# Perceiver attention: from pairs of heads with padded projections to units of four heads on row and column tiles

### What does this kernel compute?

```python
h = jnp.concatenate([x, latents], axis=1)
q = (latents @ q_w + q_b).reshape(b, k_len, NH, DH)
kv = (h @ kv_w + kv_b).reshape(b, p + k_len, NH, DH, 2)
kmat, v = (kv[..., 0], kv[..., 1])
attn = jnp.einsum('bkhd,bnhd->bhkn', q, kmat) / DH
attn = jnp.where(full_mask[:, None, None, :], attn, -jnp.inf)
attn = jax.nn.softmax(attn.astype(jnp.float32), axis=-1).astype(q.dtype)
attn_out = jnp.einsum('bhkn,bnhd->bkhd', attn, v).reshape(b, k_len, H)
attn_out = attn_out @ out_w + out_b + residual
```

### What was edited?

The layer is written anew in four units of four heads. The q and k projections lose the zero columns (two blocks of 128 rows in place of four), so that 32 rows hold two heads; for each of the two there is a q in which the other's 16 rows are zeroed by a column `keep`. A score product uses 32 rows of the array, and neighbouring products use different row tiles and different PSUM banks. The mask bias is added by a product of one row in fp32r for each pair of heads. GpSimd multiplies the probabilities by the inverse sums ahead of the transposes; before, VectorE divided the result. In the value product the values stand still, 32 columns for a head (16 of them zero), on four column tiles, and the transposed probabilities are streamed; the result is already transposed, so the transposes ahead of the output projection are gone. The residual is loaded a second time and added to the bias by GpSimd. There is one bank for all projections instead of two, and four banks for scores instead of two. The weights of the output projection are reordered to suit.

Lines that are new or stay are shown, without those that are taken out:

```diff
...
+    NU, W = 4, 32
...
+        q, k, v = sb("q", [P, 2, 2, KT, P]), sb("k", [P, 2, KT, NK]), sb("v", [P, 2, 2, H, W])
+        prob, probT = sb("prob", [P, 2, 2, 2, NK]), sb("probT", [P, 2, 2, 2, 2, P])
+        negmax, rowsum, rinv = (sb(n, [P, NU, 2, 2]) for n in ("negmax", "rowsum", "rinv"))
...
+        J = st.enter_context(nc.psum_tensor("l2_J", [P, 512], F32))
+        S = [st.enter_context(nc.psum_tensor(f"l2_S{i}", [P, 2, NK], F32)) for i in range(4)]
...
+            def project_k(b):
+                pe.wait_ge(turned_used, per_batch(b, 1, 1))
+                for m in range(KT):
                     for kt in range(KT):
+                        last = pe.matmul(J[:, m * NK:(m + 1) * NK], w["kw"][:, kt, m * P:(m + 1) * P], allT[:, kt, :], start=(kt == 0), stop=(kt == KT - 1))
+                last.then_inc(k_ready, 1)
+
+            def project_q(b):
+                pe.wait_ge(k_used, per_batch(b, 1, 1))
+                for m in range(KT):
                     for kt in range(KT):
+                        last = pe.matmul(J[:, m * P:(m + 1) * P], w["qw"][:, kt, m * P:(m + 1) * P], allT[:, kt, P:NK], start=(kt == 0), stop=(kt == KT - 1))
+                last.then_inc(q_ready, 1)
+
...
+            def scores(b, u):
+                m, gp, p = u // 2, u % 2, parity(b)
+                if u == 0:
+                    pe.wait_ge(q_used, per_batch(b, 1, 1))
+                    pe.wait_ge(mask_set, per_batch(b, 1, 1))
+                pe.wait_ge(exp_done, per_batch(b, 2 * NU, 2 * u + 2))
+                for odd in range(2):
+                    for i in range(2):
+                        r = slice((2 * gp + i) * W, (2 * gp + i + 1) * W)
+                        pe.matmul(S[2 * gp + i][:, odd, :], q[r, p, odd, m, :], k[r, p, m, :], start=(odd == 0), stop=False, skip_group_check=True)
                 for i in range(2):
+                    r = slice((2 * gp + i) * W, (2 * gp + i) * W + 1)
+                    bias = mask_bias[r, p, :].unsqueeze(1).broadcast_to([1, 2, P])
+                    pe.matmul(S[2 * gp + i][:, :, 0:P], ones[r, :], bias, start=False, stop=True, skip_group_check=True).then_inc(scores_ready, 1)
+
+            def turn(b, u):
                 for i in range(2):
+                    pe.wait_ge(prob_ready, per_batch(b, 2 * NU, 2 * u + i + 1))
+                    pe.wait_ge(probT_ready[i], per_batch(b, NU, u + 1))
+                    for odd in range(2):
+                        for t in range(2):
+                            last = pe.transpose(T[i][:, odd, t, :], prob[:, u % 2, i, odd, t * P:(t + 1) * P], ident[:])
+                    last.then_inc(t_ready, 1)
+
+            def attend(b, u):
+                a, half = u // 2, u % 2
+                if u == 0:
+                    pe.wait_ge(v_used, per_batch(b, 1, 2))
                     pe.wait_ge(att_ready, per_batch(b, 1, 1))
                 for i in range(2):
+                    pe.wait_ge(probT_ready[i], per_batch(b, NU, u + 2))
+                for t in range(2):
+                    for j in range(4):
+                        last = pe.matmul(A[W * j:W * j + W, a * P:(a + 1) * P], v[:, parity(b), t, NU * u + j, :], probT[:, u % 2, j // 2, j % 2, t, :],
+                                         start=(half == 0 and t == 0), stop=(half == 1 and t == 1))
                 last.then_inc(pv_done, 1)
 
             def step(old, b, new):
+                for u in range(NU):
                     if b is not None:
+                        scores(b, u)
+                    if new is not None and u < 3:
+                        (turn_inputs, project_k, project_q)[u](new)
+                    if old is not None and u == 3:
+                        project_out(old, new)
+                    if u >= 1 and b is not None:
+                        turn(b, u - 1)
+                    if u == 0 and old is not None:
+                        turn(old, NU - 1)
+                    if new is not None and u == 3:
+                        project_v(new)
+                    if u < 2 and old is not None:
+                        attend(old, u + 2)
+                    if u >= 2 and b is not None:
+                        attend(b, u - 2)
 
...
+            def take_q(b):
+                dve.wait_ge(q_ready, per_batch(b, 1, 1))
+                for odd in range(2):
+                    last = dve.scalar_tensor_tensor(q[:, parity(b), odd], J[:, 0:E].rearrange("p (m t) -> p m t", m=KT), w["keep"][:, odd:odd + 1],
+                                                    qb2[:, odd, :].unsqueeze(2).broadcast_to([P, KT, P]), ALU.mult, ALU.add)
+                last.then_inc(q_used, 1)
+
+            def take_v(b):
+                dve.wait_ge(v_ready, per_batch(b, 1, 1))
+                for half in range(2):
+                    def part(ap):
+                        return ap.rearrange("p (s h j d) -> p s h j d", s=4, h=2, j=4)[:, :, half]
+                    to = v[:, parity(b)].rearrange("p t (a h j) d -> p (t a) h j d", a=2, h=2)[:, :, half, :, D * half:D * half + D]
+                    last = dve.tensor_tensor(to, part(J[:]), part(vb2[:].rearrange("p t e -> p (t e)")), ALU.add)
+                last.then_inc(v_used, 1)
+
+            def unit_max(b, u):
+                for i in range(2):
+                    dve.wait_ge(scores_ready, per_batch(b, 2 * NU, 2 * u + i + 1))
+                    dve.tensor_reduce(negmax[:, u, i, :], S[2 * (u % 2) + i][:], X_AXIS, ALU.max, negate=True).then_inc(max_ready, 1)
+
+            def invert(b, u, i):
+                dve.wait_ge(exp_done, per_batch(b, 2 * NU, 2 * u + i + 5))
+                dve.reciprocal(rinv[:, u, i, :], rowsum[:, u, i, :]).then_inc(rinv_ready, 1)
+
+            def take_turned(b, u):
+                dve.wait_ge(t_ready, per_batch(b, 2 * NU, 2 * u + 5))
+                dve.wait_ge(pv_done, per_batch(b, NU, u + 1))
+                dve.tensor_copy(probT[:, u % 2, 0], T[0][:]).then_inc(probT_ready[0], 1)
+
...
             def step(old, b, new):
+                for u in range(NU):
                     if b is not None:
+                        unit_max(b, u)
+                        invert(b, u, 0)
+                    if u == 3 and old is not None:
+                        take_out(old)
+                    if new is not None and u == 1:
+                        take_k(new)
+                    if new is not None and u == 2:
+                        take_q(new)
+                    if u == 0 and old is not None:
+                        take_turned(old, NU - 1)
+                    if u >= 1 and b is not None:
+                        take_turned(b, u - 1)
+                    if b is not None:
+                        invert(b, u, 1)
+                    if new is not None and u == 3:
+                        take_v(new)
 
...
+            def probabilities(b, u):
+                for i in range(2):
+                    pool.wait_ge(rinv_ready, per_batch(b, 2 * NU, 2 * u + i + 1))
+                    pr = prob[:, u % 2, i]
+                    pool.tensor_tensor(pr, pr, rinv[:, u, i, :].unsqueeze(2).broadcast_to([P, 2, NK]), ALU.mult).then_inc(prob_ready, 1)
+
...
+            def exponentials(b, u, i):
+                act.wait_ge(max_ready, per_batch(b, 2 * NU, 2 * u + i + 1))
+                if i == 0:
+                    act.wait_ge(t_ready, per_batch(b, 2 * NU, 2 * u + 2))
+                for odd in range(2):
+                    last = act.activation(prob[:, u % 2, i, odd, :], S[2 * (u % 2) + i][:, odd, :], ACT.Exp, bias=negmax[:, u, i, odd:odd + 1],
+                                          accum_out=rowsum[:, u, i, odd:odd + 1])
                 last.then_inc(exp_done, 1)
 
             def step(old, b, new):
+                for u in range(NU):
+                    if u == 2 and old is not None:
+                        take_attended(old)
                     if b is not None:
+                        exponentials(b, u, 0)
+                    if new is not None and u == 0:
+                        take_inputs(new)
+                    if b is not None:
+                        exponentials(b, u, 1)
+                    if u == 0 and old is not None:
+                        take_turned(old, NU - 1)
+                    if u >= 1 and b is not None:
+                        take_turned(b, u - 1)
 
...
+    keep = np.zeros((2, P), np.float32)
+    for odd in range(2):
+        keep[odd, np.arange(P) // 16 % 2 == odd] = 1.0 / 16
...
```

More of the change, by code:

```diff
@@ L1211, in _, with perceiver_attention @@
             rotate(act, NB, step)
-def perceiver_attention(nc, NB, w, consts, src, kv_in, mask, row16_in, dst, prefetch):
+def perceiver_attention(nc, NB, w, consts, src, kv_in, mask, dst, prefetch):
     H, D, NK = 16, 16, 2 * P
[L1223 to L1238, removed]
+    NU, W = 4, 32
+    ident = consts["ident"]
     with ExitStack() as st:
@@ L1247, in sem @@
             return sems.new("l2_" + name)
-        lat, ctx, resid = sb("lat", [P, E]), sb("ctx", [P, E]), sb("resid", [P, 2, E])
```

(206 more changed lines are left out.)

116 lines of the change are left out of this document (16 added, 100 removed).

### What does the profiler show before the change?

The page is one execution under the profiler, slowest core; times in us unless marked ns, Lnnn a source line. Parts: engine busy times, 40 slices in busy tenths (PEclk is TensorE's granted clock), DMA queues, the critical chain, the costliest instruction groups (busy, mean ns, idle before and its releaser), DMA issues. The chain is left out here.

```text
span 3184.5 us, 51710 instructions
## 1 busy us (share of the span) xinstructions
PE 2906.1 (91%) x18392; PEld 2392.3 (75%) x18392; DVE 1604.1 (50%) x3104; ACT 1302.4 (41%) x3946; POOL 776.7 (24%) x750
## 2 busy tenths in 40 slices
PE   5777767999999999889999987999999999999969
PEld 3565555777777777678888855889998898999846
DVE  5888883544545454444555422644444544444431
ACT  1222213555555555424444412544444444444411
POOL 2333332444444444300000000322222232221100
PEclk9889788999999999989999988999999999999989
DMA  6212211000000000000000012100000000000020
GB/s 203 52 46 57 59 40 60 6 11 5 10 9 7 9 7 8 6 13 15 13 15 15 8 63 92 53 8 27 14 14 21 8 28 14 14 14 1 21 83 30
DMA packets 65210, 93.82 MB, mean 29 GB/s; under 512 B 8706, under 2 KB 50450, under 8 KB 64019
## 3 DMA queue, kind: packets, MB, share of 16 engines
q1 hardware_dynamic: 63588, 81.27, 8.6%
q0 software_dynamic: 1456, 10.49, 0.8%
HBM read 77.06 MB, written 14.68 MB: 29 GB/s over the span
## 5 line engine op out<-in xcount | busy, mean ns | idle before, releaser
L1121 POOL TENSOR_TENSOR l_prob<-l_prob,l_rinv 128x512 f32<-128x512 f32 x256 | 263.7, 1041 | 455.9 <-DVE l_rinv L1054 455.9
L1174 ACT ACTIVATE l_prob<-l_S,l_negmax 128x256 f32<-128x256 f32 x512 | 236.5, 473 | 127.2 <-DVE l_negmax L1050 121.8
L2305 ACT ACTIVATE l_k<-l_J,columns 128x512 f32<-128x512 f32 x128 | 88.2, 689 | 354.3 <-PE l_J L1906 354.0
L932 PE MATMUL l_J<-l_z,region 128*128 128x128 f32 x1024 | 212.3, 289 | 9.8 <-DMA l_u<-ctx_dram 9.8
L2172 DVE TENSOR_TENSOR l_att_lo<-l_C,l_att_hi 128x512 fp32r<-128x512 f32 x128 | 88.5, 692 | 261.5 <-ACT l_att_hi L2326 261.5
L2319 ACT ACTIVATE l_prob<-l_S,l_negmax 128x129 f32<-128x129 f32 x512 | 182.1, 368 | 88.7 <-DVE l_negmax L2157 81.1
L1520 ACT ACTIVATE l_prob<-l_S,l_negmax 128x256 f32<-128x256 f32 x256 | 119.2, 471 | 195.8 <-DVE l_negmax L1474 195.8
L933 PE MATMUL l_J<-l_u,region 128*128 128x128 f32 x1024 | 199.2, 276 | 0.0
L1060 DVE COPY l_probT<-l_T 128x512 f32<-128x512 f32 x128 | 88.6, 692 | 213.7 <-PE l_C L972 206.3
L2152 DVE TENSOR_SCALAR l_q<-l_J,l_bqs 128x512 f32<-128x512 f32 x128 | 95.7, 748 | 163.6 <-PE l_J L1906 163.6
L1050 DVE TENSOR_REDUCE l_negmax<-l_S 128x2 f32<-128x512 f32 x256 | 164.9, 686 | 25.1 <-PE l_S L947 18.7
(11 more groups left out here) (282 smaller groups left out, 7760.8 us busy)
## 6 DMA issues: line engine op xcount, KB each, us to landing
region<-v_dram SPq DMA_DIRECT2D x32, 512.0 KB, 5.0
hidden<-l_out SPq DMA_DIRECT2D x32, 128.0 KB, 1.7
region<-l_wq_dram POOLq DMA_DIRECT2D x2, 1536.0 KB, 10.9
region<-l_wi_dram POOLq DMA_DIRECT2D x2, 1536.0 KB, 14.3
l_x<-x_dram SPq DMA_DIRECT2D x8, 256.0 KB
v_dram<-l_v SPq DMA_DIRECT2D x16, 128.0 KB, 1.9
l_x_again<-x_dram SPq DMA_DIRECT2D x8, 256.0 KB
hidden<-l_out SPq DMA_DIRECT2D x8, 256.0 KB, 5.7
```

The costliest lines, as they stand in the source:

```text
L932: pe.matmul(o, w["wq"][s][:, f0:f0 + P], z[:, p, s * P:(s + 1) * P], start=True, stop=False)
L1121: pool.tensor_tensor(pr, pr, rinv[:, n, :].unsqueeze(2).broadcast_to([P, 2, L]), ALU.mult).then_inc(prob_ready, 1)
L1174: last = act.activation(prob[:, n % 4, it, :], S[n % 2][:, it, :], ACT.Exp, bias=negmax[:, n, it:it + 1], accum_out=rowsum[:, n, it:it + 1])
```

### How long did it take before?

| what | value |
|---|---|
| time before, median of 3 runs | 3184.81 us (3182.1 to 3185.13) |
| the profiled execution's own time | 3186.26 us |
| its span | 3184.5 us, mean granted TensorE clock 0.956 |
| TensorE busy, whole span | 2906.1 us (91%) |
| the changed layer | from about 1365 to about 1835 us of the span |
| ScalarE exponential of one head, 128x256 (line 1520) | 471 ns, and 198 ns for reading the sum |
| VectorE maximum of two heads, 128x512 (line 1474) | 692 ns |
| VectorE copy of a transposed pair, 128x512 (line 1441) | 689 ns |
| GpSimd product of 128x512 by a broadcast column, in the layer before (line 1121) | 1041 ns |

### What did the forecast say?

TensorE was taken to bound the layer: 16 to 18 us of work a batch, coupled with the other chain about 18.3 in place of 28.36. Over 16 batches that saves 160 us: 3025 us, between 2990 and 3070.

### Did it help?

Change in run time: -5.6%.

The changed kernel takes 3006.45 us (median of 4 runs, 3003.47 to 3012.41) against 3184.97 us before (3182.1 to 3185.58). The ratio is 0.9444, 95% interval 0.9427 to 0.946: 178.5 us less. The profiled execution of the changed kernel took 3012.41 us.

A forecast was written before the change was run, and what follows sets the result against it.

The forecast's parts named there:

- TensorE is the bound, at full clock: In the changed layer, TensorE sets the pace: busy 39.84 of 40 us at full granted clock before the change.
- The way in which the kernel could have become slower: New waits idle TensorE, halving its clock in this layer: 16 us become 32 a batch, about 3245 us; no chance given.
- products on different tiles take less time together: In the layer before, four value products on two column tiles took 1.01 us, against 1.72 for full-width ones.
- The scores: Score products on TensorE: two row tiles should bring them from 6.9 to about 3.5 us a batch.
- the values at 2 to 4: Value products on TensorE: four column tiles with 128 streamed columns should take 2 to 4 us a batch.
- TensorE's work was put at 16 to 18 us a batch: TensorE's work a batch in the changed layer, after the savings and the added one-row products: 16 to 18 us.
- The values before: Value products of the old kernel: about 0.96 us a pair, 7 us a batch, set by weight loads.
- The eight one-row mask products: New mask products on TensorE, about 1 us a batch, while four short mask products go.
- the step from there to about 18.3 us a batch: Other engines' chain, 3.4 us a unit, 16 a batch with copies, coupled with TensorE: about 18.3 us a batch.
- 16 equal batches of 10 us: Whole layer: each batch 10 us less than before, over 16 batches 160 us saved.

### Why was the prediction right, and where it was off?

The main cause: TensorE's own work set the pace of the layer before the change and sets it after, and that work shrank from 28.36 to 17.2 us a batch (17.86 with a wait of 0.68). The kernel went from 3184.97 to 3006.45 us, 178.5 us less, and TensorE's total busy time fell by 179.5 us. Three parts carry it, and for each a run that undid it alone shows its worth: with the scores put back on all 128 rows of the array the kernel took 3071.36 us (64.9 more), with all values on one column tile 3083.85 us (77.4 more), with the projections of q and k computed twice 3047.32 us (40.9 more). Their sum, 183.2 us, is close to the whole gain; it is not exactly a division of it, since these runs do not restore the old phases: the values on one tile cost 7.4 us a batch and the scores on all rows 7.7, where the kernel before needed 6.69 and 7.17.

Right: that TensorE is the bound, at full clock. It was busy 39.84 of 40 us before and 38.57 of 40 after, both at a granted clock of 1.00, which is the higher of its two levels, 2.4 GHz. The way in which the kernel could have become slower, a clock at half because TensorE idles between units, did not come: the only wait of TensorE recorded in a steady batch is 0.6 to 0.7 us long.

Right: that products on different tiles take less time together, read from another layer of the same kernel, where four products on two column tiles took 1.01 us. The scores were put at 3.5 us a batch and took 3.11; the values at 2 to 4 and took 2.42. The Trainium skill, page "TensorEngine Tiling (Array Packing)", section "Tiling Modes", says that different tiles can load weights and multiply in parallel, and its section "Overview" gives up to 4x for a dimension of 32 or less. The runs agree as far as this shape goes: the same sixteen recorded value products took 1.86 us on one column tile and 0.57 us on four, 3.3 times as long. For row tiles no run shows it apart from the smaller number of rows: the scores of a unit took 0.78 us on two tiles of 32 rows and 1.92 on all 128. The section "Performance Considerations" of this page of the Trainium skill names the swap of the standing and the streamed operand together with column tiling. Here the swap without the tiles would not have paid, with 7.4 us against 6.69.

Right in sum, off in single terms: TensorE's work was put at 16 to 18 us a batch and is 17.86 less the 0.68 us of a wait, 17.2. The values before were put at 7 us a batch from 0.96 us a pair, which would be 7.7; 0.96 is a recorded duration, and from start to start a pair takes 0.84, 6.69 a batch. The eight one-row mask products were put at about 1 us and take 1.61, no less than the four mask products that they replace (1.64).

Half wrong, though the time lay in the range: the step from there to about 18.3 us a batch, by which the chain of maximum, exponentials, inversion and GpSimd's product would come close and delay the transposes of the probabilities. In the steady batches the transposes do not wait for it. With GpSimd's product cut from 256 keys to one, the kernel took 3006.64 us and a batch 17.85 us, the same as with the full product; in a window of 40 us GpSimd was busy 4.99 us instead of 19.04. The chain is long for one unit, but TensorE has the next unit's scores and the next batch's projections ahead of it in its order, so the probabilities are there when their transposes are due.

The part of the chain ahead of GpSimd does hold TensorE up, once a batch and at a place that the prediction did not name. All projections share one PSUM bank now, and the value projection waits until VectorE has taken the output projection out of it. VectorE has an inversion ahead of that in its order, and waits 0.49 us for the exponentials that the inversion needs; TensorE loses 0.68 us a batch, where the forecast had put about 1.3 on top of some 17 us of work. A second bank, or taking out the output projection ahead of the inversion, was not tried. By the rows VectorE was free at 1531.56 us and began to take it out at 1532.22, 0.66 us later, so an estimate is that nearly all of the 0.68 us would go.

Wrong as well: the gain was counted as 16 equal batches of 10 us, 160 us. Between the second and the last batch's input transposes, 14 steps, a step fell from 28.27 to 17.79 us, which makes 147 us; the two ends of the layer gave another 33. From the first batch's transposes to the second's it is 24.1 us before and 13.2 after, and from the last batch's to the layer that follows 68.9 and 47.2. Why the ends gained was not tried apart. At the start the rows show a part of it: there TensorE works at the lower level of its clock (granted 0.50 between 1360 and 1370 us before and 0.55 after), so each piece of work that is gone saves more. The first batch's projections of q and k with their mask products took 14.2 us before, where a steady batch needs 7.26; after, the two projections took 6.7 us with 1.75 us of waits, where a steady batch needs 2.82. For the end the cause stays open. Of the 18.5 us between the 3025 us forecast and the 3006.45 us measured, the steps give about 7 (14 times 0.5 us) and the ends, 33 us where two batches of 10 were counted, the rest.

### What carries over to other kernels?

Where an engine that works in order is busy throughout, add up the distances between the starts of its phases, and price a change phase by phase: 28.36 to 17.86 us a batch came out of such a table. Then ask of each wait that the change adds whether that engine has other work ahead of it in its order; if so, the wait costs nothing, as GpSimd's 1.04 us product here. Look also at what the engine that ends a wait has to do first in its own order: here the take-out of a shared bank stood behind an inversion, and that cost 0.68 us a batch. For heads of 16 features, put neighbouring fp32 products on different row or column tiles; an estimate of what is gained can be read from another layer's tiled products in the same trace, and the ends of a pipeline are to be counted apart from its steady steps.

### What did the runs show of the hardware that was not expected?

- Four fp32 score products of 256 columns, two on each of two row tiles, took 0.78 us from their start to the next phase, and 1.92 us on all 128 rows, 2.5 times as long. Two tiles would explain a factor of two; part of the rest moves into the next phase, whose start to end is 0.40 us behind the tiled scores and 0.31 us behind the others. Together it is 1.18 against 2.23 us, 1.9 times. Why the mask products behind tiled scores take longer stays open.
- Two mask products of one row each (fp32r, 256 columns) cost 0.40 us a unit, half as much as the four score products they follow. A product with a single row is not cheap when it comes in a phase of its own.
